# Column groups for the gate logits, and eight stages with doubled buffers for the first layer's experts

## The chip, the cores and the metric

The kernel runs on one core of one Trainium2 chip. What is measured is device microseconds of one execution, as the median of several runs. The numbers of the profile are from one execution taken by the hardware profiler.

## The reference

The reference is a decoder of two layers with six sub-blocks (8192 tokens of width 256, each block followed by a layer norm of x plus its result). Two of them matter here. The first layer's attention slot is a mixture of eight experts with ternary weights and quantised activations:

```python
def act_quant(x):
    scale = 127.0 / jnp.maximum(jnp.max(jnp.abs(x), axis=-1, keepdims=True), 1e-05)
    return jnp.clip(jnp.round(x * scale), -128, 127) / scale
def bitlinear(x, norm_w, w):
    xn = rmsnorm(x, norm_w, BIT_EPS)
    ...
    return xq @ wq.T
def one_expert(w_col, gpn, gpw, dpn, dpw):
    ...                                   # tok: at most C = 768 tokens of the expert
    xin = jnp.where(valid[:, None], xf[tok], 0.0)
    h = bitlinear(xin, gpn, gpw)          # 256 -> 1024
    g, y = jnp.split(h, 2, axis=-1)
    out = bitlinear(jax.nn.silu(g) * y, dpn, dpw)   # 512 -> 256
```

The first layer's feed-forward is another mixture, whose routing starts with `scores = softmax(xt @ gate_w.T)` over eight experts; only this product, the gate logits, is touched.

## The kernel before

The kernel is a row of phases, each with its own tiles and semaphores and a barrier of all engines behind it. Each phase gives every engine a list of (lag, stage): in step s the engine runs each stage for item s - lag, in the order of the list. `pipeline` unrolls the first and last steps and loops over the middle; `unrolled` writes all steps out. Buffers of two are picked by the item's parity p.

**experts** (line 948) works through 48 slot tiles of 128 rows, two at a time: 24 items, three per expert. For an item, POOL gathers the rows of x by index (L1058, an indirect DMA), multiplies them by the norm weights (y, L1065), and takes the inverse root (L1069) of a variance from ACT's squares (L1144) and DVE's L1204; DVE finds the row maxima and scales (`sizes`, L1213 to L1225); ACT scales (yq, L1160); DVE rounds by adding and subtracting MAGIC = 1.5 x 2^23 to bf16 (yi, L1231); PE turns four 128x128 blocks in bf16 (L1100); ACT copies them to yi_t (L1138); PE multiplies by the ternary weights (L1122); ACT applies silu (L1167) and DVE the product u (L1238). The second half repeats it for 512 columns: z on POOL (L1075), squares (L1151), root (L1079), `sizes2` (L1243 to L1256, beginning with r2 times the first scale, L1246), zq (L1175), zi (L1262), turn2 (L1091), zi_t (L1133), down (L1109), and ACT scales the result into o (L1182), which SP stores. The lags are gather 0, the first half up to the scaling 1, rounding, turn, copy, matmul, silu and product 2, the second half's first part 3, its rounding, turn, matmul and output 4. So several engines work on one item within one step. yq, yi, yi_t, z, zq, zi, zi_t and the small columns have one buffer. POOL begins with a wait for both norm vectors (s_w), ahead of its first gather.

**ffn_logits** (line 1836, phase "gates") takes 32 items of two tiles (256 rows): POOL copies them out of the resident x (L1871), SP stores them to x_rows from the copy (L1859), PE turns four blocks in fp32 (L1885), ACT copies them (L1905), PE multiplies them, as stationary operand, by the gate weights of 8 columns (L1894), and DVE keeps the logits (L1913). Project is one item behind.

## Time and profile before

| | us |
|---|---|
| median of 3 runs | 3626.21 (3623.01 to 3627.93) |
| the profiled execution, its own time | 3628.55 |
| its span | 3626.8 |
| experts phase, norm vectors' DMA to the last output | 282.95 to 575.8 |
| gates phase, first turn to the next phase's first DMA | 1182.95 to 1262.97 |
| PE / DVE / ACT / POOL busy, share of the span | 79% / 75% / 48% / 40% |

Engines: PE is TensorE's matmuls, PEld its weight loads, DVE is VectorE, ACT ScalarE, POOL GpSimd, SPq the queue that issues DMAs. Busy time leaves out register, branch, semaphore and DMA-issuing instructions.
### The profile page before, as it was taken

How to read it: one execution, taken by the hardware profiler on the slowest of the kernel's cores; microseconds unless marked ns; L12 is line 12 of the kernel's file. 1: busy time of each engine (PE TensorE's matmuls, PEld its weight loads, DVE VectorE, ACT ScalarE, POOL GpSimd, SP SyncE). 2: the span in 40 equal slices, each digit the busy share in tenths (PEclk: the TensorE clock that was granted, in tenths of full speed). 3: DMA queues.
4: the chain of work that ended last, by engine and by line, in shares of the span. 5: the costliest groups of instructions: out<-in, count | busy, mean ns of one | idle time of the engine just before them, and what ended most of it. 6: DMA issues, size and time to landing. Idle time of an engine off the chain costs nothing. (4 is left out here: it accounts for less than half of the span.)

```text
span 3626.8 us, 66711 instructions
## 1 busy us (share of the span) xinstructions
PE 2865.1 (79%) x18746; PEld 2253.5 (62%) x18761; DVE 2729.3 (75%) x6281; ACT 1743.7 (48%) x3675; POOL 1456.9 (40%) x1690
## 2 busy tenths in 40 slices
PE   0213555999999824999799969999799999948887
PEld 0211223777776813888699958888566666636665
DVE  7386775888887094444388869999699999959997
ACT  6544674666665202444333312222355555548886
POOL 5105664555553201344266636666222222113322
PEclk9998666999999556999899979999899999979999
DMA  3131112112221303333321110000100000000000
GB/s 96 39 106 67 46 49 61 35 34 33 33 33 14 99 0 104 99 98 98 87 58 58 59 34 20 20 20 20 46 24 23 23 23 23 8 24 24 20 23 27
DMA packets 141547, 164.30 MB, mean 45 GB/s; under 512 B 41616, under 2 KB 124432, under 8 KB 141200
## 3 DMA queue, kind: packets, MB, share of 16 engines
q1 hardware_dynamic: 120336, 105.50, 9.4%
q0 software_dynamic: 21120, 57.70, 6.7%
q8 instruction: 44, 0.72, 0.1%
q14 instruction: 47, 0.39, 0.0%
HBM read 113.86 MB, written 49.28 MB: 45 GB/s over the span
## 5 line engine op out<-in xcount | busy, mean ns | idle before, releaser
L1654 ACT ACTIVATE xattn_probs<-xattn_shifted 128x308 f32<-128x308 f32 x512 | 235.6, 460 | 332.2 <-DVE xattn_shifted L1717 331.4
L1560 PE MATMUL xattn_ps_s<-xattn_k_diag,xattn_q_t 128*128 128x308 f32 x1024 | 350.1, 424 | 0.0
L1567 PE MATMUL xattn_ps_p<-identity,xattn_probs 128*77 128x128 f32 x2048 | 311.9, 275 | 21.0 <-ACT xattn_probs L1654 20.9
L1660 ACT COPY xattn_p_t<-xattn_ps_p 77x512 f32<-77x512 f32 x512 | 290.4, 567 | 20.0 <-PE xattn_ps_p L1567 19.6
L1567 PEld LDWEIGHTS xattn_ps_p<-identity,xattn_probs 128*77 128x77 f32 x2048 | 243.6, 148 | 60.3 <-ACT xattn_probs L1654 43.0
L1479 POOL TENSOR_TENSOR xattn_k_diag<-xattn_k_t,same_head 128x616 f32<-128x616 f32 x128 | 160.7, 1279 | 153.2 <-ACT xattn_k_t L1638 152.5
L2026 PE MATMUL chosen_ps_h<-chosen_w,chosen_x_t 128*128 x816 | 210.4, 406 | 2.2 <-DVE chosen_x_t L2108 1.8
L2220 PE MATMUL shared_ps<-shared_x_t,shared_w 128*128 128x256 f32 x1536 | 196.5, 285 | 1.4 <-DVE shared_x_t L2290 1.4
L2220 PEld LDWEIGHTS shared_ps<-shared_x_t,shared_w 128*128 128x128 f32 x1536 | 190.5, 193 | 1.8 <-DVE shared_x_t L2290 1.8
L2026 PEld LDWEIGHTS chosen_ps_h<-chosen_w,chosen_x_t 128*128 128x128 f32 x816 | 149.2, 189 | 44.5 <-issue 9.6
L1715 DVE TENSOR_REDUCE xattn_top<-xattn_ps_s 128x4 f32<-128x308 f32 x256 | 121.3, 474 | 58.8 <-PE xattn_ps_s L1560 56.3
L1577 PE MATMUL xattn_ps_v<-xattn_p_t,xattn_v 77*32 77x256 f32 x2048 | 163.6, 391 | 0.2 <-ACT xattn_mixed L1667 0.2
L1560 PEld LDWEIGHTS xattn_ps_s<-xattn_k_diag,xattn_q_t 128*128 128x128 f32 x1024 | 154.8, 191 | 0.9 <-ACT xattn_q_t L1647 0.6
L1717 DVE TENSOR_TENSOR xattn_shifted<-xattn_shifted,xattn_top 128x308 f32<-128x308 f32 x256 | 144.8, 566 | 8.8
L2190 POOL DMA_INDIRECT shared_got<-chosen_rows,shared_index x128 | 132.9, 1038 | 44.6 <-issue 44.3
L1995 POOL DMA_INDIRECT chosen_xg<-x_rows,chosen_index x136 | 131.4, 966 | 43.1 <-issue 36.2
L1992 POOL TENSOR_TENSOR chosen_gate<-minus_half 128x1 f32<-128x1 f32 x68 | 13.2, 195 | 323.6 <-DVE chosen_index L2098 323.6
L2116 DVE TENSOR_TENSOR chosen_hidden<-chosen_silu,chosen_ps_h 128x256 f32<-128x256 f32 x136 | 57.3, 421 | 111.9 <-ACT chosen_silu L2077 111.9
L1338 POOL DMA_INDIRECT xattn_got<-expert_rows,xattn_index x128 | 126.5, 988 | 37.1 <-issue 37.1
L2849 PE MATMUL conv_ps_h<-conv_x_hi,conv_up 128*128 128x512 f32 x256 | 115.2, 450 | 23.9 <-DVE conv_conv L2974 22.5
L1717 DVE TENSOR_TENSOR xattn_shifted<-xattn_ps_s,xattn_top 128x308 f32<-128x308 f32 x256 | 122.5, 478 | 8.8
L1715 DVE TENSOR_REDUCE xattn_top<-xattn_shifted 128x4 f32<-128x308 f32 x256 | 121.4, 474 | 8.8
(425 smaller groups left out, 8269.7 us busy)
## 6 DMA issues: line engine op xcount, KB each, us to landing
chosen_rows<-chosen_o SPq DMA_DIRECT2D x68, 256.0 KB, 2.2
x_resident<-in_x SPq DMA_DIRECT2D x32, 256.0 KB, 2.7
route_raw<-in_L_attn_gp_w SPq DMA_DIRECT2D x8, 1024.0 KB, 4.9
x_rows<-gates_x_in SPq DMA_DIRECT2D x32, 256.0 KB, 2.1
attention_rows<-linear_out SPq DMA_DIRECT2D x32, 256.0 KB, 2.1
xattn_rows<-attention_rows SPq DMA_DIRECT2D x32, 256.0 KB, 2.7
out<-conv_x_out SPq DMA_DIRECT2D x32, 256.0 KB, 2.1
expert_rows<-experts_o SPq DMA_DIRECT2D x24, 256.0 KB, 2.1
```

Of the source, the lines that this page charges most:

```text
L1479: last = nc.gpsimd.tensor_tensor(k_diag[:, p, c, :, :], k_t[:, c, :].unsqueeze(1).to_broadcast([P, P // DH, SC]), k.same_head[:, :].unsque ...
L1560: nc.tensor.matmul(ps_s[g % 2][:, 0:GROUP * SC], q_t[:, p, c, h * P:(h + 1) * P], k_diag[:, p, c, first:first + GROUP, :], start=True, sto ...
L1567: last = nc.tensor.transpose(ps_p[g % 2][0:SC, j * P:(j + 1) * P], probs[:, g % 2, j, :], k.identity[:, :])
L1577: last = nc.tensor.matmul(ps_v[j * WIDTH:(j + 1) * WIDTH, 0:S], v_sb[0:SC, p, gg * GROUP + j, :], p_t[0:SC, gg % 2, j, :], start=True, sto ...
L1654: nc.scalar.activation(probs[:, g % 2, :, :], shifted[:, g % 2, :, :], ACT.Exp).then_inc(s_p, 1)
L1660: nc.scalar.copy(p_t[0:SC, gg % 2, :, h * P:(h + 1) * P], ps_p[g % 2][0:SC, :].rearrange("p (n q) -> p n q", n=GROUP)).then_inc(s_pt, 1)
L1715: nc.vector.tensor_reduce(top[:, g % 2, :], src, AX.X, ALU.max).then_inc(s_top, 1)
L1717: nc.vector.tensor_tensor(shifted[:, g % 2, :, :], src, top[:, g % 2, :].unsqueeze(2).to_broadcast([P, GROUP, SC]), ALU.subtract).then_inc ...
L1995: nc.gpsimd.indirect_dma_start(xg[:, p, q, :], None, x_rows, bass.IndirectOffsetOnAxis(ap=index[:, p, q:q + 1], axis=0)).then_inc(s_xg[p], 16)
L2026: last = nc.tensor.matmul(ps_h[p][q][:, :], x_t[i][:, p, q, c, :], w13[j][:, bass.ds(e * UP + c * 2 * D, 2 * D)], start=(n_term == 0), sto ...
L2190: nc.gpsimd.indirect_dma_start(got[:, p, i, :], None, rows, bass.IndirectOffsetOnAxis(ap=index[:, p, i:i + 1], axis=0)).then_inc(s_got[p], 16)
L2220: last = nc.tensor.matmul(ps[:, m * S:(m + 1) * S], w_u[i][:, u, c, m * P:(m + 1) * P], x_t[j][:, p, c, :], start=(n == 0), stop=(n == len ...
```

## The change

In experts the eight halves become eight lags (X, XQ, TURN, U, Z, ZQ, TURN2, W = 1 to 8), each engine's part of an item mostly in a step of its own; y-side and z-side columns, z, yi_t and zi_t get two buffers, the scales four (AGO). All steps are unrolled. The gather takes its indices straight from `source` and no longer waits for the norm vectors; only the first product does. The rounding constant is added by ACT in the scaling (bias = MAGIC, fp32 result); PE turns these fp32 numbers, and it is taken off when they are copied out of PSUM: by DVE for the first half, by ACT (bias = -MAGIC) for the second. DVE's two roundings and its index copy are gone; DVE has the first copy and the output, which were ACT's; POOL scales r2.

In ffn_logits the items are eight groups of four pairs. The rows are turned straight out of the resident x and stored from it in 1 MB DMAs; ACT and DVE share the copies. The gate weights, widened to 32 columns with zeros, are now the stationary operand, and four pairs of tiles go to four column groups of the array; the logits come out turned and are turned back in two blocks per group.

```diff
--- before.py
+++ after.py
@@ experts
+    AGO = 4
...
-        ps_t = ph.bank("ps_t", BF16)
-        ps_t2 = ph.bank("ps_t2", BF16)
+        ps_t = ph.bank("ps_t")
+        ps_t2 = ph.banks("ps_t2", Q)
...
-        X, U, Z, W = 1, 2, 3, 4
+        X, XQ, TURN, U, Z, ZQ, TURN2, W = 1, 2, 3, 4, 5, 6, 7, 8
...
                 def gather(t, p):
-                    pool.wait_ge(s_index, t + 1)
...
-                                                     bass.IndirectOffsetOnAxis(ap=index[:, p, q:q + 1], axis=0)).then_inc(s_xg[p], 16)
+                                                     bass.IndirectOffsetOnAxis(ap=source[:, t * Q + q:t * Q + q + 1], axis=0)
+                                                     ).then_inc(s_xg[p], 16)
                 def product(t, p):
+                    if t == 0:
+                        pool.wait_ge(s_w, 32)
...
                 def root2(t, p):
                     pool.wait_ge(s_v2, t + 1)
-                    nc.gpsimd.tensor_tensor(r2[:, :], v2[:, :], k.minus_half[:, 0:Q], ALU.pow).then_inc(s_r2, 1)
-                pool.wait_ge(s_w, 32)
-                pipeline(pool, ITEMS, [(Z, product2), (Z, root2), (X, product), (X, root1), (0, gather)])
+                    nc.gpsimd.tensor_tensor(root[:, :], v2[:, p, :], k.minus_half[:, 0:Q], ALU.pow).then_inc(s_root, 1)
+                    pool.wait_ge(s_root, t + 1)
+                    pool.wait_ge(s_deq, t + 1)
+                    wait(pool, s_quant2, t - 1)
+                    nc.gpsimd.tensor_tensor(r2[:, p, :], root[:, :], deq[:, t % AGO, :], ALU.mult).then_inc(s_r2, 1)
+                unrolled(ITEMS, [(Z, product2), (X, product), (0, gather), (Z, root2), (X, root1)])
...
-                pipeline(pe, ITEMS, [(U, turn), (W, turn2), (U, up), (W, down)])
+                unrolled(ITEMS, [(U, up), (W, down), (TURN, turn), (TURN2, turn2)])
...
-                    nc.scalar.copy(zi_t[:, :, :, :].rearrange("p q j n -> p (q j n)"), ps_t2[:, :]).then_inc(s_t2, 1)
+                    nc.scalar.activation(zi_t[:, p, :, :, :].rearrange("p q j n -> p q (j n)"), ps_t2[:, :, :], ACT.Identity,
+                                         bias=less_magic[:, 0:1]).then_inc(s_t2, 1)
...
-                        last = nc.scalar.activation(yq[:, q, :], y[:, p, q, :], ACT.Copy, scale=quant[:, q:q + 1])
+                        last = nc.scalar.activation(yq[:, q, :], y[:, p, q, :], ACT.Identity, scale=quant[:, p, q:q + 1],
+                                                    bias=k.magic[:, 0:1])
...
-                pipeline(act, ITEMS, [(Z, squares2), (U, copy_t), (X, squares), (W, copy_t2), (U, silus), (Z, quantise2),
-                                      (W, output), (X, quantise)])
+                unrolled(ITEMS, [(Z, squares2), (X, squares), (U, silus), (ZQ, quantise2), (TURN2, copy_t2),
+                                 (XQ, quantise)])
...
+                def copy_t(t, p):
+                    dve.wait_ge(s_t_ps, t + 1)
+                    wait(dve, s_up, t - 1)
+                    v.tensor_scalar(yi_t[:, p, :, :, :].rearrange("p q c n -> p (q c n)"), ps_t[:, :], MAGIC, None,
+                                    ALU.subtract).then_inc(s_t, 1)
...
+                def output(t, p):
+                    dve.wait_ge(s_down, t + 1)
+                    dve.wait_ge(s_deq2, t + 1)
+                    wait(dve, s_out[p], landed(t, p) - 16)
+                    v.tensor_tensor(o[:, p, :, :], ps_o[:, :].rearrange("p (q d) -> p q d", q=Q),
+                                    deq2[:, t % AGO, :].unsqueeze(2).to_broadcast([P, Q, D]), ALU.mult).then_inc(s_o, 1)
-                pipeline(dve, ITEMS, [(U, integers), (W, integers2), (0, place), (Z, variance2), (X, variance),
-                                      (Z, sizes2), (X, sizes), (U, hidden)])
+                unrolled(ITEMS, [(ZQ, sizes2), (XQ, sizes), (U, hidden), (Z, variance2), (X, variance), (W, output), (TURN, copy_t)])
@@ ffn_logits
+    GROUP = 4
+    COLS = P // GROUP
+    N = B // GROUP
...
+                for i in range(N):
+                    rows = GROUP * S
+                    sp.dma_start(x_rows[i * rows:(i + 1) * rows, :].rearrange("(t p) d -> p t d", p=P),
+                                 k.x[:, i * GROUP * H * D:(i + 1) * GROUP * H * D].rearrange("p (t d) -> p t d", d=D)).then_inc(s_st, 16)
...
+                    for c in range(C):
+                        for j in range(GROUP):
+                            last = nc.tensor.matmul(ps_l[p][j * COLS:(j + 1) * COLS, 0:S], wide[:, c, :], x_t[:, p, j, c, :],
+                                                    start=(c == 0), stop=(c == C - 1), tile_position=(0, j * COLS),
+                                                    skip_group_check=True)
+                    last.then_inc(s_l_ps, 1)
...
+                unrolled(N, [(2, turn_back), (1, project), (0, turn_x)])
...
+                unrolled(N, [(1, copy_lt), (0, copy_xt)])
...
+                unrolled(N, [(2, copy_l), (0, copy_xt)])
```

## Rows read from the trace of the kernel before

**Rows 1.** By stretch, experts: us, busy (x) of PE PEld DVE ACT POOL, PEclk, DMA, GB/s.
```profile
400.00:440.00 40.00, 22.07 (x110) 12.02 (x112) 30.50 (x79) 27.53 (x64) 26.38 (x27) 0.70 0.14 43
```

**Rows 2.** Waits from 400 to 540 us: us in total, times, longest.
```profile
PE experts_ps_t L1100 <- DVE experts_yi L1231: 59.6, 13, 5.8
...
ACT experts_silu L1167 <- PE experts_ps_y L1122: 26.1, 13, 2.4
```

**Rows 3.** Groups of instructions, 400 to 540 us: count, busy us, mean ns, idle before.
```profile
L1075 POOL TENSOR_TENSOR experts_z<-experts_u,experts_down_norm 128x1024 f32<-128x1024 f32 x12 | 28.5, 2378 | 28.7 <-DVE experts_u L1238 28.7
L1058 POOL DMA_INDIRECT experts_xg<-in_x,experts_index x26 | 26.2, 1008 | 6.1 <-issue 6.1
...
L1231 DVE TENSOR_SCALAR experts_yi<-experts_yq 128x512 bf16<-128x512 f32 x13 | 18.8, 1444 | 9.4 <-ACT experts_yq L1160 9.3
L1262 DVE TENSOR_SCALAR experts_zi<-experts_zq 128x1024 bf16<-128x1024 f32 x13 | 17.5, 1349 | 0.0
...
L1151 ACT ACTIVATE experts_squares<-experts_u,experts_dequant 128x512 bf16<-128x512 f32 x24 | 17.1, 718 | 0.4 <-DVE experts_u L1238 0.4
L1167 ACT ACTIVATE experts_silu<-experts_ps_g,experts_dequant 128x512 f32<-128x512 f32 x26 | 16.5, 684 | 26.1 <-PE experts_ps_y L1122 26.1
L1065 POOL TENSOR_TENSOR experts_y<-experts_xg,experts_up_norm 128x512 f32<-128x512 f32 x13 | 16.3, 1257 | 0.0
L1175 ACT ACTIVATE experts_zq<-experts_z,experts_quant 128x512 f32<-128x512 f32 x24 | 15.9, 717 | 0.1
L1243 DVE TENSOR_REDUCE experts_amax<-experts_z 128x2 f32<-128x1024 f32 x13 | 15.7, 1206 | 0.0
L1238 DVE TENSOR_TENSOR experts_u<-experts_silu,experts_ps_y 128x1024 f32<-128x1024 f32 x12 | 14.6, 1218 | 1.5 <-ACT experts_silu L1167 1.5
...
L1133 ACT COPY experts_zi_t<-experts_ps_t 128x1024 bf16<-128x1024 bf16 x13 | 13.0, 1003 | 6.4 <-PE experts_ps_t L1091 6.4
...
L1079 POOL TENSOR_TENSOR experts_r<-experts_v,minus_half 128x2 f32<-128x2 f32 x13 | 9.5, 727 | 13.1 <-DVE experts_v L1208 13.1
...
L1246 DVE TENSOR_TENSOR experts_r<-experts_r,experts_dequant 128x2 f32<-128x2 f32 x13 | 4.8, 372 | 0.5
```

**Rows 4.** Timeline of one step: start, us, engine, line, operation.
```profile
423.39 1.26 POOL L1065 TENSOR_TENSOR experts_y<-experts_xg,experts_up_norm 128x512 f32<-128x512 f32 x1
...
423.97 0.71 DVE L1204 TENSOR_SCALAR experts_v<-experts_sq 128x2 f32<-128x2 f32 x1 [1.38 <-ACT experts_squares L1144]
```

**Rows 5.** Timeline of the stage's start.
```profile
292.74 0.19 POOL L1055 TENSOR_TENSOR experts_gate<-minus_half 128x1 f32<-128x1 f32 x1 [190.84 <-DMA experts_down_norm<-in_L_attn_dp_norm_w]
...
294.63 0.95 POOL L1058 DMA_INDIRECT experts_xg<-in_x,experts_index  x1 [0.30 <-issue]
...
297.45 1.26 POOL L1065 TENSOR_TENSOR experts_y<-experts_xg,experts_up_norm 128x512 f32<-128x512 f32 x1 [1.88 <-DMA experts_xg<-in_x,experts_index]
```

**Rows 6.** The output tile's instructions: ns min/median/max, first and last start.
```profile
L1182 ACT ACTIVATE experts_o<-experts_ps_o,experts_dequant x48: 454/470/480, 328.1 to 575.3; 128x256 f32<-128x256 f32 x48
```

**Rows 7.** Timeline of the gates: start, one step in the middle, end.
```profile
1182.95 1.57 PEld L1885 LDWEIGHTS gates_ps_x<-identity,gates_x_in 128*128 128x128 f32 x8 [8.01 <-DMA gates_wg<-in_L_ffn_gate_w]
...
1215.70 0.90 PEld L1885 LDWEIGHTS gates_ps_x<-identity,gates_x_in 128*128 128x128 f32 x4
...
1216.59 1.83 PEld L1894 LDWEIGHTS gates_ps_l<-gates_wg,gates_x_t 128*128 128x128 f32 x8
...
1262.97 0.36 SPq L716 DMA_DIRECT2D ffn_route_tri_f<-in_tri  x1
```

**Rows 8.** By stretch, gates: the columns of rows 1.
```profile
1220.00:1230.00 10.00, 10.00 (x51) 10.00 (x51) 0.70 (x4) 2.43 (x5) 2.65 (x5) 0.50 0.31 105
```

**Rows 9.** Timeline: a packed fp32 multiply at full clock.
```profile
1166.48 0.16 PEld L1577 LDWEIGHTS xattn_ps_v<-xattn_p_t,xattn_v 77*32 77x32 f32 x8 [0.33 <-issue]
1166.49 0.64 PE L1577 MATMUL xattn_ps_v<-xattn_p_t,xattn_v 77*32 77x256 f32 x8
```

**Rows 10.** A line's weight loads, fp32 turns at full clock: ns min/median/max.
```profile
L2207 PEld LDWEIGHTS shared_ps_x<-identity,shared_x_in x128: 137/141/229, 1800.0 to 2078.2; 128*128 128x128 f32 x128
```

**Rows 11.** A line's instructions in the router phase: ns min/median/max.
```profile
L595 DVE TENSOR_TENSOR router_y<-x_resident,router_norm_w x32: 685/1480/1489, 15.1 to 75.9; 128x512 f32<-128x512 f32 x32
```

More of the change, by code:

```diff
@@ L1148, in squares2 @@
                     act.wait_ge(s_u, t + 1)
-                    wait(act, s_v2, t)
+                    wait(act, s_v2, t - 1)
+                    wait(act, s_sq2, t)
                     for q in range(Q):
-                        last = nc.scalar.activation(junk2[:, q, :], u[:, p, q, :], ACT.Square, scale=deq[:, p, q:q + 1],
-                                                    accum_out=sq2[:, q:q + 1])
+                        last = nc.scalar.activation(junk2[:, q, :], u[:, p, q, :], ACT.Square,
+                                                    scale=deq[:, t % AGO, q:q + 1], accum_out=sq2[:, p, q:q + 1])
                     last.then_inc(s_sq2, 1)
@@ L1164, in silus @@
                     act.wait_ge(s_up, t + 1)
+                    act.wait_ge(s_deq, t + 1)
                     wait(act, s_u, t)
                     for q in range(Q):
-                        last = nc.scalar.activation(silu[:, q, :], ps_g[:, q, :], ACT.Silu, scale=deq[:, p, q:q + 1])
+                        last = nc.scalar.activation(silu[:, q, :], ps_g[:, q, :], ACT.Silu, scale=deq[:, t % AGO, q:q + 1])
                     last.then_inc(s_silu, 1)
@@ L1855, in _ @@
                 sp.dma_start(wg[:, :, :], row_chunks(w["gate"])).then_inc(s_w, 16)
-                def store(t, p):
-                    sp.wait_ge(s_x, t + 1)
-                    sp.dma_start(x_rows[bass.ds(t * S, S), :].rearrange("(h p) d -> p h d", p=P),
-                                 x_in[:, p, :, :]).then_inc(s_st[p], 16)
-                pipeline(sp, B, [(0, store)])
-                for p in range(2):
-                    sp.wait_ge(s_st[p], landed(B - 2 + p, p))
-            @block.gpsimd
@@ L1889, in project @@
-                def project(t, p):
-                    pe.wait_ge(s_xt, t + 1)
-                    wait(pe, s_l, t - 1)
-                    for h in range(H):
-                        for c in range(C):
-                            last = nc.tensor.matmul(ps_l[p][:, h * E:(h + 1) * E], x_t[:, p, c, h * P:(h + 1) * P],
-                                                    wg[:, c, :], start=(c == 0), stop=(c == C - 1))
-                    last.then_inc(s_l_ps, 1)
-                pipeline(pe, B, [(0, turn_x), (1, project)])
+                pe.wait_ge(s_wide, 1)
@@ new lines, in turn_x @@
+                def turn_x(i, p):
+                    for j in range(GROUP):
+                        wait(pe, s_xt_odd if j % 2 else s_xt_even, (i - 1) * GROUP // 2 + j // 2 + 1)
+                        for c in range(C):
+                            for h in range(H):
+                                at_x = ((i * GROUP + j) * H + h) * D + c * P
+                                last = nc.tensor.transpose(ps_x[j][:, c * S + h * P:c * S + (h + 1) * P],
+                                                           k.x[:, at_x:at_x + P], k.identity[:, :])
+                        last.then_inc(s_xt_ps, 1)
@@ L1907, in _, with copy_xt, copy_lt @@
-                pipeline(act, B, [(0, copy_xt)])
+                def copy_xt(i, p):
+                    for j in range(0, GROUP, 2):
+                        act.wait_ge(s_xt_ps, i * GROUP + j + 1)
+                        wait(act, s_l_ps, i - 1)
+                        nc.scalar.copy(x_t[:, p, j, :, :].rearrange("p c n -> p (c n)"), ps_x[j][:, :]).then_inc(s_xt_even, 1)
+                def copy_lt(i, p):
+                    act.wait_ge(s_l_ps, i + 1)
+                    wait(act, s_t_ps, i)
+                    nc.scalar.copy(l_t[:, :], ps_l[p][:, 0:S]).then_inc(s_lt, 1)
@@ L1909, in _ @@
+                unrolled(N, [(1, copy_lt), (0, copy_xt)])
             @block.vector
             def _(dve):
[L1911 to L1915 removed]
+                nc.vector.memset(wide[:, :, :], 0.0).then_inc(s_zero, 1)
+                dve.wait_ge(s_w, 16)
+                dve.wait_ge(s_zero, 1)
@@ new lines, in _, with copy_xt, copy_l @@
+                nc.vector.tensor_copy(wide[:, :, 0:E], wg[:, :, :]).then_inc(s_wide, 1)
+                def copy_xt(i, p):
+                    for j in range(1, GROUP, 2):
+                        dve.wait_ge(s_xt_ps, i * GROUP + j + 1)
+                        wait(dve, s_l_ps, i - 1)
+                        nc.vector.tensor_copy(x_t[:, p, j, :, :].rearrange("p c n -> p (c n)"), ps_x[j][:, :]).then_inc(s_xt_odd, 1)
+                def copy_l(i, p):
+                    dve.wait_ge(s_t_ps, i + 1)
+                    here = logits[:, i * GROUP * H * E:(i + 1) * GROUP * H * E].rearrange("p (j h e) -> p j h e", j=GROUP, h=H)
+                    back = ps_t[:, 0:H * P].rearrange("p (h j n) -> p j h n", h=H, j=GROUP)
+                    nc.vector.tensor_copy(here, back[:, :, :, 0:E]).then_inc(s_l, 1)
```

219 lines of the change are left out of this document (102 added, 117 removed).

## The prediction

> **What bounds the kernel now.** The change touches two of the kernel's stages, so I read each stage by itself, in this order: its busy time by stretch, its waits, its groups of instructions, and then one step of its timeline.
>
> *Experts.* One step of the software pipeline handles one item (two slot tiles). In the stretch from 400 to 540 us POOL issues 26 gathers and 12 products of the hidden rows [rows 3], so about 12.5 items pass in 140 us: 11.2 us a step. No engine is full: in a stretch of 40 us, 3.6 steps, DVE is busy 30.5, ACT 27.5, POOL 26.4 and PE 22.1 us, at a granted clock of 0.70, that is at 1.2 GHz for more than half of the time [rows 1]. What paces the stage is a path through several engines: PE's turn waits for DVE's rounding (59.6 us of the 140), and ACT's silu for PE (26.1 us) [rows 2]. Within one step an item has to go ACT scale, DVE round, PE turn, ACT copy, PE multiply, ACT silu, DVE product. On top of that DVE is held up by POOL: a 128x2 operation begun at 423.97 takes 0.71 us and ends at 424.68, just as POOL's product does, which began at 423.39 and takes 1.26 [rows 4]. The two roundings average 1.44 and 1.35 us [rows 3], and the larger, twice as wide, is no slower: what they wait for is POOL, not their data.
>
> *Gates.* PE never stops. Per pair of tiles it turns four blocks in 0.90 us and multiplies by the gate weights in 1.83 us of weight loads [rows 7], for only 8 columns of moving data; the stretch shows PE busy 10.00 of 10 us at clock 0.50, which is 1.2 GHz [rows 8]. The block runs from the first turn at 1182.95 to the next stage's first DMA at 1262.97 [rows 7].
>
> **The change, experts: the engines' loads per step.**
> *DVE* is busy 30.5/40 x 11.2 = 8.5 us a step. It loses the two roundings (1.44 + 1.35), the index copy (about 0.16) and the scaling of r2 (0.37 [rows 3]). It gains the output and the copy of the turned rows, each 128x512 read from PSUM; the nearest row, a 128x1024 product from PSUM, takes 1.22 [rows 3], so I take 0.68 each (bounds: half of 1.22, 0.6, and the rounding's mean of 1.44, if reading PSUM does not keep POOL away). 8.5 - 3.3 + 1.36 = 6.5 us, plus about 1 us of gaps inside the two chains: 7.5 us.
> *ACT* is busy 27.5/40 x 11.2 = 7.7 us. It loses two outputs of 0.47 [rows 6] and a copy of half the 1.00 us of the wider one [rows 3], about 0.6; the wider copy becomes an activation with a bias from fp32, 1.0 to 1.2. About 6.3 us. The bias added in the two scalings is taken at nothing: it is one more operand of the same instruction, and the wider copy carries the bound for it.
> *PE* changes 12 bf16 turns into fp32 ones. Four fp32 turns take 0.90 us at 1.2 GHz [rows 7], 0.225 each, against about 0.1 now; at the higher clock 0.14 each [rows 10]. That is +1.4 us at the low clock. PE's work of a step is then about 7.8 us at 1.2 GHz (now 22.1/40 x 11.2 = 6.2) and 3.9 at 2.4, below the step at either.
> *POOL* is busy 26.4/40 x 11.2 = 7.4 us, plus 0.5 us of issue gaps between gathers. It takes over the scaling of r2, with a wait on its own root before it: +0.25 to 0.4. 8.3 us: the most loaded engine.
> So an unhindered step is 8.3 us. Hindrance: after variance2 the hidden product on POOL (2.38 [rows 3]) begins some 2 us later and lies over the small operations of the two sizes chains, and the next product (1.26) follows at once. By the 0.71 us row such an operation waits for the product's end: once for each product, at most 1.4 + 1.3 us, which lifts DVE's 7.5 to at most 10.2. I take 9.0; bounds 8.3 and 10.2. Another row shows the same hold: an operation with two SBUF inputs takes 0.69 us alone and 1.48 beside a POOL product [rows 11]. The Trainium skill ("GPSIMD Engine Reference", Specifications) says that the contention is with DVE instructions in a two-port mode or with two SBUF inputs; by that rule the two new 128x512 operations, reading PSUM, escape it, and no row of these two shapes exists yet to confirm it.
> The waits that go (one stage per engine and step, buffers doubled) are replaced by waits one step old. The longest remaining ring is PE's turn2, ACT's zi copy, row scaling, squares, silu, DVE's product, output and copy, then PE's whole step: about 10.3 us of others plus PE's 7.8 or 3.9, over two steps: 9.0 us at the low clock, 7.1 at the high. It does not bind beyond 9.0.
>
> **Experts: fill, middle, drain.** Today POOL waits for both norm vectors before anything; the gather is issued after 292.74 and lands at 297.45, where the first product starts [rows 5]. The change gathers before that wait, so the first product starts at about 292.8: -4.7 us. During the fill each step is POOL's: product 1.26, two gathers 2.3 with gaps, then the landing, 2.8 us from the last issue (294.63 to 297.45 [rows 5]) less its own 0.95: 5.7 us. The fifth step begins at about 315. Steps 5 to 7 at 8.3: 340. Seventeen full steps, 8 to 24, at 9.0: 493. Four drain steps without gathers, 5.8 each (DVE's hidden half with output and copy): 516. The last item's remaining chain (reduction 1.2, scaling 1.4, turn 1.5, copy 1.1, matmul 1.5, output 0.7): 524. Today the last output begins at 575.3 [rows 6], and its store lands about 2.5 us later, at 578. **Experts: -54 us**; with the step at 8.3 it is -66, at 10.2 -34. The 8 lags instead of 4 cost four more drain steps, which are in this sum.
>
> **Gates.** The copy on POOL goes (hidden behind PE, worth nothing) and eight 1 MB stores replace 32. Stores: today's rate is 105 GB/s with the DMA engines 0.31 busy [rows 8], so 8.4 MB need at least 25 us, less than PE does. PE, per group of four pairs: 16 turns, 3.6 us cold or 16 x 0.14 = 2.25 warm; the packed multiply is 8 matmuls, 16 records: the same form, 8 records, takes 0.64 us at the high clock [rows 9], so 1.3 warm and 2.6 cold; two back-turns 0.3 or 0.45; and a stall of about 0.45 for the last copy, which is queued just ahead of the multiply. 4.3 us warm, 7.0 cold. ACT (two copies and a small one, 1.6 us) and DVE (1.6 us) stay below. Eight groups, plus 0.4 for the widened weights and 4 us of tail: warm after about 10 us, the block ends near 1224 instead of 1263: **-39 us**; cold to the end it ends near 1243: -20. I take warm, since stretches that mix these two forms ran at the higher level [rows 9, 10]; the present one, turns and narrow multiplies, ran at the lower [rows 8]. The Trainium skill ("TensorEngine Tiling (Array Packing)", Key Properties) warns that changing the tiling mode drains the array, which speaks against 16 such switches; the 0.64 us already contains a switch in and out, so the sum is the same by both.
>
> **Sum.** The profiled execution took 3628.55 us (its span is 3626.8), and the median of the runs, 3626.21, is 2.3 below it. 3628.6 - 54 - 39 = 3535.6; less 2.3: 3533. Stages before and between are untouched.
>
> **Rivals.**
> 1. *The clock does not rise in the gates* (turns dominate, and the engine stalls once a group): -20 there, 3552. For: today PE is busy all the time and still gets 0.50 [rows 8]. Against: the same fp32 turns and the packed form are found at the higher level elsewhere [rows 9, 10]. 0.20.
> 2. *The experts' step stays near 11 us*, since the many small cross-engine waits, not the engines, pace it, and POOL's and DVE's alternate hold locks in: 17 x 2 = 34 less gained, 3567. For: today no engine is full either [rows 1]. Against: each stage now depends on work one step old. 0.18; together with rival 1, 3586, 0.07.
> 3. *Slower than before.* The small DVE operations (about 12 a step) are each held by a separate POOL instruction instead of twice a step. POOL's instructions last 0.7 to 2.4 us [rows 3]; the gain of 93 us is used up at 9.0 + 93/17 = 14.5 us a step, that is when seven to eight of them are each held for 0.7 us or more. At ten holds of 0.7 the step is 7.5 + 7 = 14.5 and nothing is gained; at ten of 0.9 it is 16.5 and the time 3533 + 17 x 7.5 = 3660. Against: the small scaling of r2 takes 0.37 us on average [rows 3], while POOL gathers; the row of 0.71 is beside a product [rows 4]. 0.05.
> 4. *Fetching straight-line code* instead of loops could stall the engines; the sum has nothing for it, and a us per engine and step would be 3560 at worst; contained in rival 2's chance.
>
> **How the numbers follow.** The forecast (step 8.3 to 10.2, gates warm) has 0.50: 3533. Its own range is 3521 to 3553. Eight in ten: I leave out rival 3 and the far tail below 3515; the joint case at 3586 is the upper end. Range 3515 to 3586. 0.2% of 3626 is 7 us, about what a measurement can tell from no change: every case but rival 3 is beyond it. Faster 0.93, same 0.02, slower 0.05.
>
> **What would show it.** Starts of successive outputs some 9.0 us apart; POOL with next to no idle time between 340 and 490; DVE's 128x512 copy and output at 0.6 to 0.7 us each, also beside POOL's products (if they take 1.4 or more, the hold reaches PSUM operands too, and the step passes 10); first product at 292.8; first output near 340. In the gates: granted clock 1.00 from the second or third group, block length near 42 us, four packed multiplies inside 0.7 us, the last store landed before the last logits. I am wrong on the whole if the outputs lie 11 us apart, or if the stages behind the gates lose clock.

## The result, and the profile after

The changed kernel takes **3536.97 us** (median of 4 runs, 3534.11 to 3541.95), the kernel before took 3626.43 beside it: ratio 0.9756, interval 0.9739 to 0.9773. In a second series the changed kernel took 3539.72 us (ratio 0.9752, 0.9738 to 0.9765). The forecast was 3533, with a range of 3515 to 3586.

Each phase is measured on SP's queue, from its own first DMA to the next phase's first DMA. In the profiled executions:

| phase | before | after | difference | forecast |
|---|---|---|---|---|
| before the experts | 282.95 | 282.68 | -0.3 | 0 |
| experts | 282.95 to 579.29: 296.3 us | 282.68 to 530.49: 247.8 us | -48.5 | -54 |
| between them | 601.9 | 601.6 | -0.2 | 0 |
| gates | 1181.15 to 1262.97: 81.8 us | 1132.13 to 1168.18: 36.1 us | -45.8 | -39 |
| rest | 2363.8 | 2364.2 | +0.4 | 0 |
| span | 3626.8 | 3532.3 | -94.4 | -93 |

**Experts.** First the busy time by stretch (columns as in [rows 1]) of the kernel after:

```profile
400.00:440.00 40.00, 22.32 (x117) 13.86 (x120) 38.86 (x84) 32.87 (x72) 32.98 (x37) 0.85 0.21 66
```

Against [rows 1], DVE went from 30.5 to 38.9 of 40 us: one engine is now full. PE's own busy time hardly moved, while more items pass; its granted clock is 0.85 instead of 0.70.

The output tile of after, the row that answers to [rows 6] (ns min/median/max, first and last start), and the stores behind it:

```profile
L1261 DVE TENSOR_TENSOR experts_o<-experts_ps_o,experts_dequant x24: 683/684/693, 348.2 to 526.5; 128x512 f32<-128x512 f32 x24
L1039 SPq DMA_DIRECT2D expert_rows<-experts_o x24: 359/360/377, 349.0 to 527.3; - x24
```

Most outputs lie 8.8 us apart, where they lay 11.2 apart before; the last eight intervals, the drain, are 8.7, 7.6, 6.6, 5.8, 4.3, 3.6, 6.0 and 3.7. One step on POOL, then on DVE (timelines of after: start, us, engine, line, operation):

```profile
401.38 0.73 POOL L1082 TENSOR_TENSOR experts_root<-experts_v,minus_half 128x2 f32<-128x2 f32 x1 [0.95 <-DVE experts_v L1212]
402.19 0.19 POOL L1086 TENSOR_TENSOR experts_r<-experts_root,experts_dequant 128x2 f32<-128x2 f32 x1
402.34 0.69 POOL L1071 TENSOR_TENSOR experts_r<-experts_v,minus_half 128x2 f32<-128x2 f32 x1
403.01 2.35 POOL L1078 TENSOR_TENSOR experts_z<-experts_u,experts_down_norm 128x1024 f32<-128x1024 f32 x1
405.33 1.28 POOL L1066 TENSOR_TENSOR experts_y<-experts_xg,experts_up_norm 128x512 f32<-128x512 f32 x1
406.58 0.18 POOL L1052 TENSOR_TENSOR experts_gate<-minus_half 128x1 f32<-128x1 f32 x1
406.93 1.06 POOL L1055 DMA_INDIRECT experts_xg<-in_x,source  x1 [0.17 <-issue]
408.29 0.96 POOL L1055 DMA_INDIRECT experts_xg<-in_x,source  x1 [0.30 <-issue]
410.20 0.72 POOL L1082 TENSOR_TENSOR experts_root<-experts_v,minus_half 128x2 f32<-128x2 f32 x1 [0.95 <-DVE experts_v L1212]
```

```profile
401.88 0.68 DVE L1201 TENSOR_SCALAR experts_yi_t<-experts_ps_t 128x512 bf16<-128x512 f32 x1
402.47 1.21 DVE L1244 TENSOR_REDUCE experts_amax<-experts_z 128x2 f32<-128x1024 f32 x1
403.71 1.67 DVE L1246 TENSOR_TENSOR experts_amax<-experts_amax,experts_r 128x2 f32<-128x2 f32 x1
405.42 1.22 DVE L1247 TENSOR_SCALAR experts_size<-experts_amax 128x2 f32<-128x2 f32 x1
406.67 0.17 DVE L1248 TENSOR_SCALAR experts_amax<-experts_r 128x2 f32<-128x2 f32 x1
```

POOL's two products end at 405.36 and 406.61. L1246, begun at 403.71, ends at 405.38; L1247, begun at 405.42, ends at 406.64. The next operation, after both, takes 0.17. So each product holds one small DVE operation to its own end, 1.67 + 1.22 - 2 x 0.17 = 2.6 us a step. L1201 and L1261, 128x512 from PSUM, take 0.68 us. And POOL waits 0.95 us a step for DVE's variance (L1212), which stands behind all this in DVE's list.

The start of the phase (after, POOL), which answers to [rows 5]:

```profile
283.55 1.21 POOL L1055 DMA_INDIRECT experts_xg<-in_x,source  x1 [0.65 <-issue]
285.07 0.95 POOL L1055 DMA_INDIRECT experts_xg<-in_x,source  x1 [0.30 <-issue]
293.35 1.26 POOL L1066 TENSOR_TENSOR experts_y<-experts_xg,experts_up_norm 128x512 f32<-128x512 f32 x1 [7.33 <-DMA experts_down_norm<-in_L_attn_dp_norm_w]
```

**Gates.** By stretch (columns as in [rows 8]), then the timeline of the first group and of the second group's start, all of after:

```profile
1130.00:1140.00 10.00, 5.12 (x36) 4.22 (x37) 2.20 (x6) 1.49 (x3) 0.00 (x0) 0.59 0.71 247
1140.00:1150.00 10.00, 8.12 (x85) 6.43 (x84) 4.51 (x9) 4.32 (x9) 0.00 (x0) 1.00 1.09 385
1150.00:1160.00 10.00, 8.78 (x97) 6.76 (x98) 3.33 (x8) 4.05 (x8) 0.00 (x0) 1.00 0.60 210
```

```profile
1134.00 3.28 PEld L1882 LDWEIGHTS gates_ps_x<-identity,x_resident 128*128 128x128 f32 x16 [7.74 <-DVE gates_wg_wide L1926]
...
1138.52 0.62 PEld L1892 LDWEIGHTS gates_ps_l<-gates_x_t,gates_wg_wide 128*32 128x32 f32 x16 [1.25 <-issue]
1138.56 1.07 PE L1892 MATMUL gates_ps_l<-gates_x_t,gates_wg_wide 128*32 128x256 f32 x16 [0.88 <-DVE gates_x_t L1932]
1139.55 1.73 PEld L1882 LDWEIGHTS gates_ps_x<-identity,x_resident 128*128 128x128 f32 x16 [0.41 <-issue]
```

The first 16 turns take 3.28 us of weight loads, the next 16 take 1.73: from the second group on PE runs at a granted clock of 1.00, 2.4 GHz, where the kernel before stayed at 0.50 [rows 8]. A group takes 3.8 us (the turns begin at 1139.56 and, six groups on, at 1162.39). The stores move 385 GB/s meanwhile.

### The profile page after: what moved, and what is told of

The parts are those of the page before. It is cut to its first block and busy times, and to the rows that moved or that the text cites. A ratio compares the mean times of both kernels' runs of the same rounds, so it can differ in the third digit from the quotient of the medians.

```text
span 3532.3 us, 65154 instructions
## 1 busy us (share of the span) xinstructions
PE 2800.2 (79%) x18635; PEld 2200.7 (62%) x18649; DVE 2731.9 (77%) x6228; ACT 1717.5 (49%) x3595; POOL 1436.3 (41%) x1682
```

## The experiments

Two things were to be told apart: what in the gates gives the gain (the packed multiply, the clock, the stores), and what sets the experts' step (DVE held by POOL, as the theory has it, or rings of waits, paths on which several engines wait for each other in turn, and the depth of the pipeline, as rival 2 has it). The lengths of both phases are from one profiled execution of each run; the times of e2 to e8 are single executions too, those of the others medians:

| kernel | experts, us | step, us | gates, us | time, us |
|---|---|---|---|---|
| before | 296.3 | 11.2 | 81.8 | 3626.43 |
| after | 247.8 | 8.8 | 36.1 | 3536.97 |
| e1 new gates only | 295.4 | 11.2 | 38.0 | 3587.72 |
| e2 four stages deep | 236.1 | 8.6 | 35.9 | 3522.36 |
| e3 rounding back on DVE | 260.4 | 9.5 | 38.0 | 3548.41 |
| e4 old multiply in the gates | 251.4 | 8.8 | 81.0 | 3584.84 |
| e5 rounding on ACT alone | 270.4 | 9.0 to 10.8, mean 10.0 | 81.9 | 3606.38 |
| e6 small operations moved, turns first | 278.1 | 9.7 to 10.6 | 38.4 | 3566.42 |
| e7 the same, six stages deep | 244.1 | 8.4 to 8.7 | 35.9 | 3530.80 |
| e8 wait for the norms first | 251.2 | 8.8 | 36.2 | 3532.47 |
| e9 as e6, turns last | 236.2 | 8.0 | 36.0 | 3527.00 |
| e10 as e2, timed | 236.4 | 8.6 | 38.0 | 3522.01 |
| e11 as after, timed | 249.5 | 8.8 | 36.1 | 3539.72 |

After, e4 and e11 have the same experts' code: 247.8, 251.4 and 249.5 us, so one profiled phase is good to about 2 us either way. The stages behind the gates, the same code in every run, take 2358.2 us (e8) to 2368.8 (e11), so two single times a few us apart tell nothing. And the gates' phase is 36 us or 38 to 38.4 with the same code, by when the clock rises: in e10 the first packed multiply still takes 1.93 us and the second 1.07, in e2 already the first takes 1.07.

**e1.** The kernel before with the new `ffn_logits` alone.

> The kernel before with the new gates phase alone; the experts are as before. Theory (the two parts add): the gates phase, from its first DMA to the next phase's first, takes 36 us as in the changed kernel instead of 82, the experts keep their 296 us, and the time is 3626 - 46 = 3580 us, ratio 0.987. Rival (the clock in the gates came from the earlier or shorter experts phase, by where the phase falls in time): the phase runs partly at 0.50 and takes 45 to 60 us, the time is 3590 to 3605.

3587.72 us, ratio 0.9885 (0.9868 to 0.9901); the phase is 38.0 us, the experts' 295.4. The gates' part of the gain does not need the rest: the phase gives 43.8 us, the ratio 36 to 48. The time is 8 us above the expected 3580: 2 us are the phase, and the stages behind it took 4.1 us longer in this execution than before.

**e4.** The changed kernel, where the gates' logits are again multiplied with x as the weights and 8 columns moving; the eight large stores and the turning of four pairs at once stay, the turn back of the logits goes.

```diff
-    last = nc.tensor.matmul(ps_l[p][j * COLS:(j + 1) * COLS, 0:S], wide[:, c, :], x_t[:, p, j, c, :], ...,
-                            tile_position=(0, j * COLS))
+    last = nc.tensor.matmul(ps_l[p][:, at_l:at_l + E], x_t[:, p, j, c, h * P:(h + 1) * P], wg[:, c, :], ...)
```

> The changed kernel with the old multiply in the gates: the turned rows are the stationary operand and the 8 columns of gate weights the moving one; the groups of four, the turns straight from the resident x, the 1 MB stores and the copies shared by ACT and DVE stay. Theory (the gain is the packed multiply and the clock that comes with it): the granted clock stays at 0.50, PE needs 32 x (0.90 + 1.83) = 87 us as before, the phase takes about 88 to 92 us, the kernel 52 to 56 more than the changed one. Rival (the clock rises because PE no longer waits for POOL's copy): 32 x (0.43 + 0.92) = 43, the phase takes 46 to 50 us, 12 us more than the changed one.

The phase is back at 81.0 us, less than the 88 to 92 expected, as the clock is not at 0.50 throughout. The granted clock by stretch, and one group late in the phase (e4):

```profile
1180.00:1190.00 10.00, 9.17 (x54) 8.80 (x54) 1.61 (x3) 1.17 (x2) 0.00 (x0) 0.66 0.01 2
1200.00:1210.00 10.00, 9.17 (x44) 8.80 (x43) 1.61 (x3) 1.17 (x2) 0.00 (x0) 0.50 0.00 0
```

```profile
1179.99 5.06 PE L1894 MATMUL gates_ps_l<-gates_wg,gates_x_t 128*128 128x8 f32 x32 [0.83 <-ACT gates_x_t L1906]
1184.91 3.65 PE L1882 MATMUL gates_ps_x<-identity,x_resident 128*128 128x128 f32 x16
```

PE is busy 9.17 of 10 us and the clock is 0.50 and 0.66 in these two stretches (up to 0.74 in others); the 32 multiplies cost 5.06 us against 1.07 packed, and the same 16 turns 3.65 against 1.97. The stores are long over at 1180 (2 GB/s), and the phase is as long as before. So the gain comes from the packed multiply and the clock that it brings; the stores and POOL's lost copy give 1 us at most.

**e3.** The changed kernel with ACT's plain scaling, and the rounding again a DVE operation of its own from SBUF to bf16, ahead of bf16 turns; everything else stays.

```diff
-    nc.scalar.activation(yq[:, q, :], y[:, p, q, :], ACT.Identity, scale=quant[:, p, q:q + 1], bias=k.magic[:, 0:1])
+    nc.scalar.activation(yq[:, q, :], y[:, p, q, :], ACT.Copy, scale=quant[:, p, q:q + 1])
+    v.tensor_scalar(yi[:, :, :], yq[:, :, :], MAGIC, MAGIC, ALU.add, ALU.subtract).then_inc(s_yi, 1)
```

> The changed kernel's eight lags, with the rounding put back on DVE: ACT scales without the constant, DVE rounds to bf16 (128x512 and 128x1024, each at the head of its step), PE turns bf16, DVE and ACT copy plainly. Theory (DVE is full, 38.7 of 40 us): DVE gets 0.43 + 0.68 us more, and one of the two roundings waits for POOL's hidden product in place of a small operation, so the step is 9.8 us instead of 8.8 and the phase 15 to 22 us longer. Rival (PE or POOL paces, and fp32 turns cost PE what the rounding cost DVE): the step stays within 0.3 us of 8.8.

Step 9.5, phase 260.4 us: 9 to 13 us longer than the three executions of the changed experts. e3, groups from 400 to 480 us:

```profile
L1256 DVE TENSOR_TENSOR experts_amax<-experts_amax,experts_r 128x2 f32<-128x2 f32 x9 | 15.5, 1726 | 0.3
...
L1257 DVE TENSOR_SCALAR experts_size<-experts_amax 128x2 f32<-128x2 f32 x9 | 10.8, 1204 | 0.3
...
L1212 DVE TENSOR_SCALAR experts_zi<-experts_zq 128x1024 bf16<-128x1024 f32 x8 | 5.5, 684 | 0.0
...
L1207 DVE TENSOR_SCALAR experts_yi<-experts_yq 128x512 bf16<-128x512 f32 x8 | 3.3, 415 | 0.0
```

The two holds are as long as in after, and DVE is as full (38.86 of 40 us); what it is given to do lengthens the step, 0.7 us for roundings of 0.68 + 0.42. In this order they are not held: before, they averaged 1.35 and 1.44 [rows 3]. The expected 9.8, and 15 to 22 us for the phase, were too much, in part because the copy behind a bf16 turn takes 0.41 us instead of 0.68. DVE is busy without a gap in both kernels and more work on it lengthens the step, so DVE sets the changed kernel's step, as the theory has it.

**e5.** The kernel before with the rounding done by ACT's bias and taken off in the copies behind the turn; four stages, single buffers and the loops stay.

```diff
-    nc.scalar.activation(yq[:, q, :], y[:, p, q, :], ACT.Copy, scale=quant[:, q:q + 1])
+    nc.scalar.activation(yq[:, q, :], y[:, p, q, :], ACT.Identity, scale=quant[:, q:q + 1], bias=k.magic[:, 0:1])
-    nc.tensor.transpose(ps_t[...], yi[:, q, c * P:(c + 1) * P], k.identity_bf[:, :])
+    nc.tensor.transpose(ps_t[...], yq[:, q, c * P:(c + 1) * P], k.identity[:, :])
-    nc.scalar.copy(yi_t[...], ps_t[:, 0:Q * C * P])
+    nc.scalar.activation(yi_t[...], ps_t[:, :], ACT.Identity, bias=less_magic[:, 0:1])
-    dve: [(U, integers), (W, integers2), (0, place) ...]
+    dve: [(0, place) ...]
```

> The kernel before with only the rounding changed: ACT adds the constant in the two scalings, PE turns fp32, ACT takes it off in its two copies; DVE's two roundings are gone. Four lags, single buffers, loops, ACT's outputs, the old gates. Theory (new, after the four-lag run: the old step of 11.2 us was the path through the two roundings and POOL's hold on them, not the number of lags): the step falls by 1.5 to 2.8 us, to 8.4 to 9.7, and the kernel by 35 to 60 us. Rival (the doubled buffers and the copies and outputs moved from ACT to DVE were needed for it): the path now runs over ACT, which gets no work off, the step is 10.3 to 11.2 and the kernel at most 20 us faster.

Phase 270.4 us, step 10.0 on average: 26 of the 48 us come with this edit alone (the single time, 3606.38, is 23.5 below the kernel before beside it). That is less than the theory wanted (8.4 to 9.7) and more than the rival allowed (10.3 to 11.2). No engine is full now (ACT, the busiest, 67.2 of 80 us, DVE 52.3); the step is a path through engines (e5, waits from 400 to 480 us):

```profile
PE experts_ps_t L1097 <- ACT experts_yq L1159: 31.0, 8, 5.2
POOL experts_z L1072 <- DVE experts_u L1236: 19.6, 9, 2.8
...
DVE experts_v L1211 <- ACT experts_squares L1150: 17.1, 9, 2.4
```

POOL waits 2.2 us and DVE 1.9 us in each of some nine steps. So rival 2's mechanism is real: without the rest of the change (moves, second buffers, unrolled lists) waits between engines would have kept the step near 10.0.

**e2 and e10.** The changed kernel, whose stages stand four steps deep instead of eight, in an order for it; buffers, rounding and moves stay.

```diff
-        X, XQ, TURN, U, Z, ZQ, TURN2, W = 1, 2, 3, 4, 5, 6, 7, 8
+        X, XQ, TURN, U, Z, ZQ, TURN2, W = 1, 1, 2, 2, 3, 3, 4, 4
-    pool: [(Z, product2), (X, product), (0, gather), (Z, root2), (X, root1)]
+    pool: [(Z, product2), (Z, root2), (X, product), (X, root1), (0, gather)]
-    pe:   [(U, up), (W, down), (TURN, turn), (TURN2, turn2)]
+    pe:   [(TURN, turn), (TURN2, turn2), (U, up), (W, down)]
-    dve:  [(ZQ, sizes2), (XQ, sizes), (U, hidden), (Z, variance2), (X, variance), (W, output), (TURN, copy_t)]
+    dve:  [(TURN, copy_t), (Z, variance2), (X, variance), (ZQ, sizes2), (XQ, sizes), (U, hidden), (W, output)]
```

> The changed kernel with the experts' lags set back to 1, 1, 2, 2, 3, 3, 4, 4 and the lists in the old order (turn, copy, matmul, silu and product of an item in one step); buffers, the rounding constant on ACT and all moves between engines stay. Theory (the depth makes the step equal to DVE's load): the path through PE and DVE within the step comes back, the step is 9.7 to 10.4 us instead of 8.8, the shorter drain gives back some 8 us, and the experts phase is 10 to 25 us longer than the changed kernel's 248. Rival (what counts are the operations taken from DVE and the hold by POOL, not the depth): the step stays at 8.8 and the phase gets shorter by the drain, 8 us.

> The kernel of e2_four_lags again, timed. If the 12 us that its experts' phase was shorter than the changed kernel's in one profile (236.1 against 247.8 us) are real, its median is 3519 to 3528 us, under the changed kernel's on the same chip by 8 to 16 us, and the ratio to the kernel before 0.970 to 0.974. If they were scatter between executions, the two medians lie within 5 us of each other.

The theory on record here was wrong: the depth is not what the step needs. With four stages it is 8.6 us, not 9.7 to 10.4, and the fill is shorter: from the first product to the first output 29.4 us (e10: 293.55 to 322.93) instead of 54.9 (348.24 - 293.35). Timed beside each other, e10 takes 3522.01 us (3520.21 to 3526.42, ratio 0.9709, 0.9695 to 0.9722), e11, the changed kernel, 3539.72; 17.7 us, of which the experts' phases show 13.1; the stages behind the gates were 5.6 us longer in e11's profiled execution, which is their scatter. PE waits for ACT here instead of POOL for DVE, and two small operations are held for a shorter time (e2, groups from 400 to 480 us):

```profile
L1246 DVE TENSOR_TENSOR experts_amax<-experts_amax,experts_r 128x2 f32<-128x2 f32 x9 | 8.7, 967 | 0.3
L1212 DVE TENSOR_SCALAR experts_v<-experts_sq 128x2 f32<-128x2 f32 x9 | 6.4, 709 | 1.1 <-ACT experts_squares L1155 1.1
```

**e6 and e7.** Is the hold what the step costs? In the changed kernel, POOL issues both products back to back and then its powers, and DVE does the two reductions and the output while the products run, and the small operations behind them; PE's turns stand first in its list. The output is taken one step later. e7 is the same six stages deep, with the output back in the last step and ACT's second copy ahead of its silu.

```diff
-    pool: [(Z, product2), (X, product), (0, gather), (Z, root2), (X, root1)]
+    pool: [(Z, product2), (X, product), (Z, root2), (X, root1), (0, gather)]
-    dve:  [(ZQ, sizes2), (XQ, sizes), (U, hidden), (Z, variance2), (X, variance), (W, output), (TURN, copy_t)]
+    dve:  [(W + 1, output), (ZQ, peak2), (TURN, copy_t), (XQ, peak), (Z, variance2), (X, variance),
+           (ZQ, sizes2), (XQ, sizes), (U, hidden)]
-    pe:   [(U, up), (W, down), (TURN, turn), (TURN2, turn2)]
+    pe:   [(TURN, turn), (TURN2, turn2), (U, up), (W, down)]
```

> The changed kernel's eight lags and all its operations, with other lists: on DVE both row maxima, the copy and the output stand ahead of the small operations, which now come when POOL's two products are over; the output is one lag later; PE turns first; POOL gathers last. Theory (the step of 8.8 us is DVE's 6.3 us of work and 2.5 us of two small operations held by POOL's products): the held operations fall from 1.66 and 1.20 us to 0.2 or so, the step to 7.9 to 8.2 us, where POOL's 7.9 us bound it, and the phase gets 10 to 16 us shorter. Rival (POOL paces already and the holds only fill DVE's idle time): the step stays within 0.2 us of 8.8.

> The same order with six lags: the first half's turn, copy, matmul and silu in one step (their copy early, the product last on DVE), the second half's turn, copy, matmul and output in one. Theory (lags beyond what hides the waits only lengthen the drain): the step is 8.0 to 8.4 us and the drain 8 to 14 us shorter than the eight-lag order's, so the experts phase takes 220 to 228 us against 248 of the changed kernel and 236 of the four-lag one. Rival (with turn, matmul and silu in one step the path binds again): the step is 8.8 to 9.5 and nothing is gained on the four-lag kernel.

The holds went, and the kernel got slower: a miss. So is e7, though less (step 8.4 to 8.7 and phase 244.1 us, where 8.0 to 8.4 and 220 to 228 were expected). e6, groups and waits from 400 to 480 us:

```profile
L1252 DVE TENSOR_SCALAR experts_size<-experts_amax 128x2 f32<-128x2 f32 x8 | 1.4, 169 | 0.3
...
L1251 DVE TENSOR_TENSOR experts_amax<-experts_amax,experts_r 128x2 f32<-128x2 f32 x8 | 1.2, 153 | 0.0
```

```profile
PE experts_ps_t L1098 <- ACT experts_yq L1165: 30.9, 8, 3.9
ACT experts_silu L1174 <- PE experts_ps_y L1129: 26.7, 8, 3.7
```

With the turns first, PE can multiply only when ACT has scaled, and ACT waits for that multiply with its silu ahead of its next scaling: turn, turn, multiply, silu, scaling, a ring inside one step. Each of its two waits costs 3.3 to 3.9 us in a step. The holds and the ring had been changed together, so e6 alone does not settle what the holds cost.

**e9.** e6 with PE's list put back, and the turn's copy behind the small operations.

```diff
-    pe:   [(TURN, turn), (TURN2, turn2), (U, up), (W, down)]
+    pe:   [(U, up), (W, down), (TURN, turn), (TURN2, turn2)]
```

> The changed kernel with the same eight stages, but GpSimd issues both of its products back to back and then its powers, the two peaks (tensor_reduce) are taken off the chains of the small operations and stand ahead of them on VectorE, and the output is taken one step later. It is e6_reordered with TensorE's list put back to up, down, turns, and the turn's copy put back behind the small operations. Theory (VectorE's small operations that start beside a GpSimd product are held until it ends, and the changed kernel pays this once per product): the small operations now start when GpSimd is on its powers or waits, L1251 and L1252 stay near 0.15 us as in e6_reordered, the ring over the turns of that run is open again, and the step falls from 8.8 to 7.8 to 8.2 us; the experts' phase is 228 to 238 us and the kernel 3515 to 3527 us. Rival (the step of the changed kernel is set by a ring of waits through several engines, and the holds only fill idle time in it): the step stays at 8.6 us or more, the phase at 243 us or more, the kernel at 3530 us or more, though the small operations are short.

The step is 8.0 us, the phase 236.2, the time 3527.00 (3523.03 to 3531.58, ratio 0.9724, 0.9709 to 0.9739), with the same operations and buffers as the changed kernel: 10 to 13 us less by order alone, the output's later step included. POOL sets the step now. One step of it and the held operation (e9, timelines of POOL and of DVE):

```profile
406.71 2.36 POOL L1078 TENSOR_TENSOR experts_z<-experts_u,experts_down_norm 128x1024 f32<-128x1024 f32 x1
409.03 1.27 POOL L1066 TENSOR_TENSOR experts_y<-experts_xg,experts_up_norm 128x512 f32<-128x512 f32 x1
410.41 0.73 POOL L1083 TENSOR_TENSOR experts_root<-experts_v,minus_half 128x2 f32<-128x2 f32 x1
```

```profile
406.39 1.21 DVE L1247 TENSOR_REDUCE experts_amax<-experts_z 128x2 f32<-128x1024 f32 x1
407.63 0.69 DVE L1220 TENSOR_REDUCE experts_amax<-experts_y 128x2 f32<-128x512 f32 x1
408.36 1.97 DVE L1213 TENSOR_SCALAR experts_v<-experts_sq 128x2 f32<-128x2 f32 x1
410.24 0.15 DVE L1208 TENSOR_SCALAR experts_v<-experts_sq 128x2 f32<-128x2 f32 x1
```

The product of the step before begins at 398.66, this one at 406.71, and POOL does nothing between them but its own instructions and the issue of its gathers. The small operations of the two chains are free (L1251 0.15 us); the first small one in DVE's list, L1213, still is held and takes 1.48 us on average. The two reductions run beside the product unheld. E9 changes the lists of POOL and DVE together, so it shows what the order is worth; that all of it comes from the holds is argued, not shown.

**e8.** The changed kernel, where POOL waits for both norm vectors before its first gather, as before.

```diff
-                    if t == 0:
-                        pool.wait_ge(s_w, 32)
...
+                pool.wait_ge(s_w, 32)
                 unrolled(ITEMS, [(Z, product2), (X, product), (0, gather), (Z, root2), (X, root1)])
```

> The changed kernel with POOL's wait for both norm vectors put back ahead of its first gather. Theory: the first product starts 4.7 to 5.0 us later, at 298.2 instead of 293.35, every later step moves by the same, and the phase is 4.5 to 5 us longer. Rival (the fill is hidden, since the first steps wait for gathers anyway): the phase is within 1 us.

The first product starts 14.2 us into the phase (297.65 - 283.41) instead of 10.6 to 10.7 in after, e4 and e11: 3.6 us later. The phase is 251.2 us against 247.8, 249.5 and 251.4, on average 1.6 longer, which is inside their scatter. That the earlier gather is worth its 3.6 us agrees with this and isn't shown by it.

**e11.**

> The changed kernel as it is, timed beside the two others. 3534 to 3542 us, as before. Its experts' phase shows how far the same code scatters from one profiled execution to the next: 247.8 us in the first profile; the same experts' code with the old multiply took 251.4. Whoever holds that the phase is exact expects 247 to 249; with the scatter seen so far 247 to 252.

3539.72 us (3534.45 to 3542.25), phase 249.5. The same two operations are held for 1654 and 1204 ns, in the first profile 1658 and 1204: the hold is exact, the scatter lies in the drain. From the first product to the last output it is 233.2, 236.8 and 234.9 us in the three executions.

## Why the prediction was right, point by point

**The sum** held (-94.4 us of span against -93), but its two terms were off by 5.5 and 6.8 us in opposite directions. That they cancel is luck.

**Step of the experts: 9.0 forecast, 8.8 measured**, but not quite by the working. The forecast had DVE at 7.5 us unheld and a hold of up to 2.7, and took a value inside 8.3 to 10.2. DVE is full: 38.86/40 x 8.8 = 8.55 us a step, of which 2.6 are holds, so 6.0 are its own work, and the gaps in its chains are 0.25 us, not the 1.0 that I allowed. The hold is nearly the whole 2.7. A too long DVE and a too short hold made up for each other, which is luck too. That it is one small operation for each product, and that the PSUM operands escape (0.68 us, the value taken), was as said. The Trainium skill ("GPSIMD Engine Reference", Specifications) limits the contention to DVE instructions in a two-port mode or with two SBUF inputs. The trace agrees for the 0.68 us (one SBUF input at most) and for the reductions of e9. Of the two held ones L1246 has two SBUF inputs, as the page says; L1247, a scalar operation, has one, and no run here shows in which mode it ran.

**POOL as the unhindered limit, 8.3 forecast**: e9 shows it, at 8.0.

**Rival 2** (the step stays near 11) fell, but its mechanism did not: e5 stands at 10.0 with engines waiting for each other, and in e6 one list in another order made a ring that costs more than both holds. What opened them in the changed kernel is something that e2 has and e5 has not: from e5 to e2, both four stages deep, the phase goes from 270.4 to 236.1 us. That is the second buffers, the moves between engines, the unrolled lists and the earlier gather together; no run takes them apart. The eight stages had no share in it: with them the phase is 12 to 15 us longer than e2's, some 4 of them by the step (8.8 against 8.6), the rest by fill and drain.

**Experts -54 forecast, -48.5 measured; the term that was mis-sized is the end of the phase.** The fill went nearly as forecast: first product 293.35 (forecast 292.8), fifth step at 316.01 (315), eighth at 341.19 (340). The holds begin with the very first hidden product (after, POOL, then DVE), but cost the fill little:

```profile
316.01 2.34 POOL L1078 TENSOR_TENSOR experts_z<-experts_u,experts_down_norm 128x1024 f32<-128x1024 f32 x1
```

```profile
316.42 1.95 DVE L1221 TENSOR_TENSOR experts_amax<-experts_amax,experts_r 128x2 f32<-128x2 f32 x1
318.40 1.20 DVE L1222 TENSOR_SCALAR experts_size<-experts_amax 128x2 f32<-128x2 f32 x1
```

The first output comes at 348.2 instead of 340, because it stands last but one in DVE's list, 7 us into its step; the forecast gave it the step's start. The seventeen full steps take 149.6 us (forecast 153), the four drain steps 23.1 (23), to 513.9 (516). The last item's chain was taken at 8 us and takes 13.3, from its reduction at 513.89 to the output's end at 527.24 (after):

```profile
518.34 1.52 ACT L1181 ACTIVATE experts_zq<-experts_z,magic,experts_quant 128x512 f32<-128x512 f32 x2 [2.61 <-PE experts_ps_t L1106]
524.29 1.11 ACT L1139 ACTIVATE experts_zi_t<-experts_ps_t,experts_less_magic 128x1024 bf16<-128x1024 f32 x1 [3.43 <-PE experts_ps_t L1106]
526.55 0.69 DVE L1261 TENSOR_TENSOR experts_o<-experts_ps_o,experts_dequant 128x512 f32<-128x512 f32 x1 [3.02 <-PE experts_ps_o L1116]
```

The sum had the last item alone. But zq has one buffer, so its scaling waits for the turn of the item before, and its own turn stands in PE's list behind that item's down multiply. The sum also compared 524, the end of the last output, with 578, the landing of the last store: with the 2.5 us of a landing the same working gives -51.5. Measured, the next phase begins 3.3 us after the last output's end.

**Gates -39 forecast, -45.8 measured; the term that was mis-sized is the group's PE time**, 3.8 us instead of 4.3: 3.5 us over seven groups. Sixteen turns take 1.73 us (0.108 each) where [rows 10] gave 0.14 each, and the packed multiply 1.07 where twice [rows 9] gave 1.3. The first group took 5.6 us instead of 7.0, since only its turns ran at the low clock (its multiply already takes 1.07), and the tail 2.0 instead of 4: a ninth group would begin at 1166.2, and the next phase begins at 1168.18. The clock rose before the first multiply, so rival 1 fell. Its own case, packed and at the low clock, shows for one group in e10: 6.4 us (turns at 1120.45 and 1126.86), where the forecast had 7.0. E4 is another case: without the packed multiply the clock stays at 0.50 to 0.74, and the phase needs 81 us.

**Rival 3** (slower, ten operations held one by one) didn't come about: two are held, since the others stand in DVE's queue behind them and run when both products are over, at 0.15 to 0.23 each.

**ACT's bias** was taken at nothing. It costs 0.09 us for each 128x512 (807 ns against 717 in [rows 3]), and 0.09 for the wider copy (1092 against 1003), on an engine that has room: ACT is busy 32.9 of 40 us, 7.2 a step where 6.3 was forecast.

## What to carry to other kernels

Ask of every small VectorE operation what GpSimd does at that moment, and put the reductions and the operations on PSUM beside its long instructions and the small ones behind them: order alone was worth 0.8 us a step here. Deeper stages did not pay: depth has to be bought with fill and drain, so try the same buffers with fewer stages (3522 us against 3540). A list put in a new order to open one wait has to be read for the ring that it closes. And a TensorE that is busy all the time isn't necessarily at full clock: the kernel before had it at 0.50 with PE busy 10.00 of 10 us [rows 8], and packing four multiplies side by side took away 4 us a group and gave the clock back too.

E9's order with e10's fewer stages, which might give both gains, wasn't tried.

## What the runs showed of the hardware that was not expected

- A held operation is not always let through at the first product's end. L1246, with two SBUF inputs, began 1.65 us before the end of the hidden product and ended with it; L1213 in e9, a scalar operation, began at 408.36, 0.71 us before that product's end (409.07), and went on to the end of the next one (410.30). Both pairs of products follow without a gap. The kind of the operation does not decide it: in after a scalar operation (L1247) begun at 323.97 went on for 2.30 us and ended with the hidden product (323.90 + 2.35), not with the next one. Why they differ stays open.
- The granted clock of the experts' stretch rose from 0.70 to 0.85 though PE's busy share stayed at 0.55 and 0.56.
- Sixteen packed records of 256 columns take 1.07 us between full-array turns, and the turns behind them start without a gap in PE's records (1138.56 + 1.07 = 1139.63, next turns from 1139.56): the two switches of tile shape show no cost there. Only the weight loads, at 1139.55, come 0.41 us after the last ones.
- Stores of 1 MB each reached 385 GB/s from 1140 to 1150 us; before, with PE as its pace, the phase ran at 105 [rows 8].
